# Expert matrices requested per matrix instead of per chunk, and one matmul per norm sum replaced by a VectorE add

**Trace summary.** How to read it: one execution, slowest core, us unless ns; L and a number is a source line. 1 busy time by engine, 2 the same in 40 slices (tenths; PEclk the granted TensorE clock), 3 DMA queues, 4 the chain that set the end, 5 groups by cost and what they waited for, 6 DMA issues and landing times.

```text
span 2414.3 us, 41765 instructions; the slowest of 8 cores (2396.1 to 2414.3 us)
## 1 busy us (share of the span) xinstructions
PE 2050.6 (85%) x15449; PEld 1457.8 (60%) x15449; DVE 943.1 (39%) x2392; ACT 832.5 (34%) x1107; POOL 243.4 (10%) x300
## 2 busy tenths in 40 slices
PE   5899999999999999998886179878686787877877
PEld 3577777777777777777442057656464555555542
DVE  5454444545454554533454732322031222222216
ACT  5445455555645455566455010000000000000005
POOL 0000000000000000010000012111111111211103
PEclk9999999999999999999997579989898998988988
DMA  9789697979889797889988949999999999999898
GB/s 245 163 114 114 108 122 113 111 109 118 111 114 114 106 122 115 106 148 108 164 219 173 158 97 245 224 243 233 242 233 238 229 228 244 231 235 214 215 271 311
DMA packets 65639, 423.09 MB, mean 175 GB/s; under 512 B 10242, under 2 KB 10788, under 8 KB 37284
## 3 DMA queue, kind: packets, MB, share of 16 engines
q0 software_dynamic: 29952, 242.51, 67.7%
q1 hardware_dynamic: 34128, 177.22, 22.3%
q10 hardware_dynamic: 1364, 0.70, 0.1%
HBM read 593.68 MB, written 158.33 MB: 311 GB/s over the span
## 4 chain that ended last, share of the span: by engine, by line
PE 64%; DMA 16%; DVE 6%; another core or an unknown queue 4%; ACT 3%; issue 3%; DVEq 2%; ACTq 1%; SPq 0%; POOL 0%; POOLq 0%
PE pA L711 20%; PE pS L631 9%; PE pF L665 8%; PE pY L1321 7%; DMA s_w1c<-w 6%; PE pG L1306 5%; PE pV L1306 5%; DMA s_w2c<-sc_w 4%; PE pF L678 4%; DMA s_w2c<-w 2%; DMA s_w1c<-sc_w 2%; DVE s_oh L1246 1%; PE pF L530 1%; PE pH L510 1%
## 5 line engine op out<-in xcount | busy, mean ns | idle before, releaser
L817 ACT ACTIVATE s_et<-pS,s_bias 128x1024 bf16<-128x1024 f32 x512 | 569.8, 1114 | 462.3 <-PE pS L631 458.9
L711 PE MATMUL pA<-s_v,s_et 128*128 128x257 bf16 x4096 | 546.7, 274 | 17.8 <-DVE s_oc L736 7.9
L711 PEld LDWEIGHTS pA<-s_v,s_et 128*128 128x128 bf16 x4096 | 388.9, 98 | 132.4 <-issue 59.8
L1358 ACT ACTIVATE s_gs<-pG 128x512 bf16<-128x512 f32 x128 | 76.4, 597 | 846.7 <-PE pG L1306 846.7
L1306 PE MATMUL pG<-s_xgT,s_w1c 128*128 128x256 bf16 x2048 | 256.4, 288 | 107.1 <-DMA s_w1c<-w 88.6
L631 PE MATMUL pS<-s_qt,s_kt 128*128 128x256 bf16 x2048 | 307.4, 273 | 3.8 <-ACT s_et L817 2.0
L1306 PEld LDWEIGHTS pG<-s_xgT,s_w1c 128*128 128x128 bf16 x2048 | 209.8, 103 | 146.5 <-issue 111.9
L1321 PE MATMUL pY<-s_w3c,s_hb 128*128 128x512 bf16 x1024 | 261.0, 413 | 32.3 <-DMA s_w3c<-w 32.3
L1390 DVE TENSOR_TENSOR s_hb<-pV,s_gs 128x512 bf16<-128x512 f32 x128 | 88.4, 691 | 460.6 <-PE pV L1306 459.7
L1306 PE MATMUL pV<-s_xgT,s_w2c 128*128 128x256 bf16 x2048 | 239.2, 276 | 22.9 <-DMA s_w2c<-w 22.9
L1306 PEld LDWEIGHTS pV<-s_xgT,s_w2c 128*128 128x128 bf16 x2048 | 202.1, 99 | 65.3 <-issue 29.4
(11 more groups left out here) (235 smaller groups left out, 1646.6 us busy)
## 6 DMA issues: line engine op xcount, KB each, us to landing
sc_w<-w POOLq DMA_DIRECT2D x108, 1024.0 KB, 13.3
s_w1c<-sc_w SPq DMA_DIRECT2D x36, 1024.0 KB, 25.5
s_w2c<-sc_w SPq DMA_DIRECT2D x36, 1024.0 KB, 33.7
s_w3c<-sc_w SPq DMA_DIRECT2D x36, 1024.0 KB, 40.6
s_w1c<-w POOLq DMA_DIRECT2D x28, 1024.0 KB, 41.2
s_w2c<-w POOLq DMA_DIRECT2D x28, 1024.0 KB, 57.0
s_w3c<-w POOLq DMA_DIRECT2D x28, 1024.0 KB, 59.6
s_xstage<-x SPq DMA_DIRECT2D x16, 512.0 KB, 8.2
```

The source lines that it names most:

```text
L711: ins = t.matmul(pA[qt][:, 0:257], s_et[q % 4][:, i * 256 + qt * 128: i * 256 + qt * 128 + 128], s_v[h % 2][:, kt * 257:(kt + 1) * 257], s ...
L817: s.activation(s_et[q % 4][:], pS[q % 2][:], AF.Exp, bias=s_bias[:, h % 2:h % 2 + 1], scale=SCALING).then_inc(exp_s, 1)
L1358: s.activation(s_gs[c % 2][:, k * 512:(k + 1) * 512], pG[k][:], AF.Silu).then_inc(silu_s, 1)
```

**Old kernel.**

| what | value |
|---|---|
| time, median of 3 runs | 2420.44 us (2419.39 to 2425.7) |
| the profiled execution: its time; span of the slowest core | 2416.14 us; 2414.3 us (core 7) |
| TensorE matmul busy | 2050.6 us (85%) |
| VectorE / ScalarE / GpSimd busy | 943.1 us (39%) / 832.5 us (34%) / 243.4 us (10%) |
| mean granted TensorE clock over the cores | 0.928 to 0.936 |
| chain that ended last | TensorE 64%, DMA 16%, VectorE 6% |
| s_w1c from the float32 matrices, request to landing, median | 41.2 us (28 loads) |
| s_w1c from the cast copies, request to landing, median | 25.5 us (36 loads) |

**Task.**

```python
# attention, per head: Q1, Q2, K1, K2 of 128 columns each, V of 256
A1 = einsum('bhqd,bhkd->bhqk', Q1, K1) * scaling
A2 = einsum('bhqd,bhkd->bhqk', Q2, K2) * scaling
attn = softmax(A1) - lam * softmax(A2)
O = einsum('bhqk,bhkd->bhqd', attn, V)      # then RMS norm, scale, output product
...
x = x + layernorm(attention(layernorm(x)))
# experts: 16 experts, each takes its top 256 tokens of the row
gate  = silu(einsum('becd,edf->becf', expert_inputs, w1))     # 1024 -> 2048
value = einsum('becd,edf->becf', expert_inputs, w2)
out   = einsum('becf,efd->becd', gate * value, w3)            # 2048 -> 1024
# out is weighted and added back to its tokens
x = x + layernorm(experts(layernorm(x)))
```

**Modification.** The column sum of squares takes one matmul over the sum of both halves; VectorE adds the halves beforehand. In the expert stage each matrix waits for the last use of its own place: w1 for the gate product (`gate_t`), w2 for the value product (`val_t`), w3 for the down product (`y_t`), on both queues. The waits of the last 8 chunks for the chunk before are taken out, except one: the copies of chunk 62 wait until the second matrix of chunk 61, the last that is not cast beforehand, has landed.

```diff
     def norm_tensor(t, slot):
-        for et in range(2):
-            ins = t.matmul(pF[1][0:1, :], s_oc_b[:], s_sq[:, slot * 1024 + et * 512: slot * 1024 + (et + 1) * 512],
-                           start=(et == 0), stop=(et == 1))
-        ins.then_inc(nm_t, 1)
+        t.matmul(pF[1][0:1, :], s_oc_b[:], s_sq[:, slot * 1024 + 512: slot * 1024 + 1024],
+                 start=True, stop=True).then_inc(nm_t, 1)
...
-        v.tensor_mul(s_sq[:, slot * 1024 + et * 512: slot * 1024 + (et + 1) * 512], dst, dst).then_inc(sq_v, 1)
+        ins = v.tensor_mul(s_sq[:, slot * 1024 + et * 512: slot * 1024 + (et + 1) * 512], dst, dst)
+        if et:
+
+            v.drain()
+            ins = v.tensor_add(s_sq[:, slot * 1024 + 512: slot * 1024 + 1024],
+                               s_sq[:, slot * 1024 + 512: slot * 1024 + 1024], s_sq[:, slot * 1024: slot * 1024 + 512])
+        ins.then_inc(sq_v, 1)
...
     def load_chunk(g, c):
+
+        if c >= RING:
+            g.wait_ge(gate_t, 2 * (c - RING + 1))
+        load_w1(g, c)
+        if c >= RING:
+            g.wait_ge(val_t, 2 * (c - RING + 1))
+        load_w2(g, c)
         if c >= RING:
             g.wait_ge(y_t, c - RING + 1)
-        load_w1(g, c)
-        load_w2(g, c)
         load_w3(g, c)
...
     def ffn_sync(y):
         for n, c in enumerate(CAST):
-            y.wait_ge(y_t, c - RING + 1)
-            if c >= IN_ORDER and c - 1 not in CAST:
+
+            if c - 1 == LAST_WAY:
                 second_there(y, c - 1)
             for i in range(3):
                 y.wait_ge(cast_out[i], 16 * (n + 1))
+            y.wait_ge(gate_t, 2 * (c - RING + 1))
             y.dma_start(s_w1c[c % RING][:], sc_w[0].ap()[c]).then_inc(w1b_in[c % RING], 16)
+            y.wait_ge(val_t, 2 * (c - RING + 1))
             y.dma_start(s_w2c[c % RING][:], sc_w[1].ap()[c]).then_inc(w2b_in[c % RING], 16)
+            y.wait_ge(y_t, c - RING + 1)
             y.dma_start(s_w3c[c % RING][:], sc_w[2].ap()[c]).then_inc(w3b_in[c % RING], 16)
 
-
-    IN_ORDER = NCH - 8
+    LAST_WAY = max(c for c in range(NCH) if c not in CAST)
...
             if c not in CAST:
-                if c >= IN_ORDER and c - 1 in CAST:
-                    second_there(g, c - 1)
                 load_chunk(g, c)
```

**Forecast.** Attention was taken as bound by TensorE, the expert stage by its transfers. Gains of 12 + 9 + 4 = 25 us off 2420.4 gave 2396 us, range 2382 to 2412.

**Outcome.** The kernel now needs 0.91% less time.

The changed kernel takes 2399.2 us (median of 4 executions, 2397.36 to 2404.35) against 2420.44 us: ratio 0.9909, 95% interval 0.9891 to 0.9926, 21 us less. The profiled execution took 2399.53 us, 16.6 us less than the profiled one of before; its slowest core, core 0, has a span of 2396.4 us.

What follows compares the result with a forecast made beforehand.

Steps and rivals of the forecast that it cites:

- The strongest way to a slower kernel: Near the end, without ordering waits: two 20 us stalls with only the attention gain, 2448 us; slower was given 0.05.
- The failing step: Attention: VectorE, busy about half the time, takes drain and add; sums used at least three steps later; 12 us gain.
- 12 + 9 + 4 = 25 us: Gains forecast: 12 us from attention's column sums, 9 us at the expert stage's start, 4 us near its end.

Runs made afterwards that it cites:

- all requests alone: Kernel before with only the changed weight requests, ordering waits gone as in the change, two matmuls per column sum; ratio 0.9946, 2405.5 us.
- sums alone: Kernel before with only the column-sum change, one matmul and the add on VectorE, all weight requests as before; ratio 0.9974, 2412.3 us.
- sums without the add: Kernel before with one matmul per column sum, no drain or add, first half's squares left out, requests as before; ratio 0.9960, 2408.9 us.

**Why the prediction was right, and which terms were off.**

**The main cause is the start of the expert stage.** The forecast was that DMA, idle for the 20 us in which TensorE does its first expert products, would start its stream about 12 us earlier, for a gain of 9 us. The mechanism was right: the first request for a matrix into a used ring place left 13.6 us earlier (6.6 instead of 20.2 us after the first gate product), and idle DMA time in the first 30 us of the stage fell from 21.7 to 8.6 us (means of cores). With the early requests for chunks 5 to 9 alone, everything else as before, idle DMA time fell to 8.2 us and the kernel took 15.0 us less (ratio 0.9938, 0.9925 to 0.9951), which is no less than with all the new requests (13.1 us) and most of what the whole change gave (21 us). The size was somewhat too small: the stretch up to chunk 16 became 10 to 12 us shorter.

Where the expert stage gained and lost can be read chunk by chunk. The table is worked out from the starts of the first gate products (mean of 8 cores of one execution of each kernel, us, with a standard error of 0.4 to 1.6 us):

| from, to | before | whole change | all requests alone | requests of chunks 5 to 9 alone | sums alone | sums without the add |
|---|---|---|---|---|---|---|
| chunk 0 to 16 | 196.6 | 186.7 | 184.7 | 184.2 | 197.2 | 195.8 |
| chunk 16 to 56 | 620.8 | 623.3 | 625.2 | 621.4 | 620.1 | 620.0 |
| chunk 56 to the last product of the residual sum | 164.2 | 158.6 | 159.7 | 165.2 | 164.9 | 165.0 |

Kernels that ask for the matrices of a stretch in the same way agree within about 3 us in it.

**The middle lost a little where the forecast put nothing.** The forecast was that earlier requests there only lengthen the queue. DMA is busy throughout there, before (shares of 1.00 to 1.03 from 1460 to 2180 us of core 7) and after (1.01). From chunk 16 to 56 the two kernels with early requests took 623.3 and 625.2 us, the four without them 620.0 to 621.4 us: early requests cost some 2 to 5 us here, 3.6 us between the means. Why they cost time is not shown. Both kinds of load share the DMA engines whichever engine issues them, as the Trainium skill, "DMA: Bandwidth & Descriptors", Issuing engines are not separate DMA queues, states; this trace agrees in so far as the share stays near 1 of the 16 engines with loads of both queues under way, and no run times one queue alone.

**The last chunks gave what was forecast, and the feared stall came once.** The forecast put 4 us on the ordering waits near the end, from 8 us of idle DMA. From chunk 56 to the end the two kernels without these waits took 158.6 and 159.7 us, the four with them 164.2 to 165.2 us: 4.5 to 6.6 us less. About half of it lies in the stage and half behind its last down product (50.2 and 51.3 us instead of 53.0 to 54.5 us). In the two faster kernels the last chunks are also asked for earlier, and no run has one without the other, so how much of this the ordering waits are worth is not shown. The strongest way to a slower kernel was told as two stalls of 20 us, in which a late chunk's first matrix lands behind matrices needed later. One such stall came: TensorE waits 14.5 us for the first matrix of chunk 58 (mean of cores, 12.1 to 17.5 us). On core 7 this matrix was asked for at 2194.0 us and landed at 2257.2 us, behind all six of chunks 59 and 60, which were asked for later (from 2200.9 us on) and landed from 2219.7 to 2256.4 us. It cost nothing on balance, because the waits of before at chunks 58, 59, 61 and 62, 16.6 us together, are gone. That the kernel with the early requests of chunks 5 to 9 alone is as fast as the one with all requests (0.9938 against 0.9946, intervals overlapping) is thus a loss in the middle against a gain at the end.

**The column sums gave half of what was forecast.** The forecast was 12 us, from 56 matmuls in attention at 0.236 us; the price was nearly right, 0.217 us measured, 12.2 us over 56. With one matmul and no add, attention fell by 10.7 us (where the other 1.5 us went is not shown); with the add, by 5.2 us, and the time by 6.3 us (ratio 0.9974). So the drain and the add on VectorE cost 5.5 us of attention, although VectorE is busy only half of the time. The failing step was that the add is harmless because each sum is used three steps later. The sum was indeed never late, but in two steps of each head the next thing behind the add in VectorE's program is the scaled attention output, which TensorE needs two steps later and which had been ready only just in time: it begins 0.50 us later with the add, and 0.16 us of that was to spare (times of one such place on core 7). These steps grew by 327 and 361 ns, 0.69 us per head, 4.8 us over 7 heads; steps that turn an output with no add ahead of it did not grow (1549 ns with and without). The trace names 2.6 us of the 4.8 us as waits for that tile (14 waits beyond the long one at the end).

That a 512-column matmul costs 217 ns where TensorE is full also fits the Trainium skill, "TensorE: Matmul & The Clock Gate", Wait — 56ns, not 53.3ns?, which gives 215.7 ns from start to start at 2.4 GHz; here the granted clock was 1.00 in the stretch from 100 to 1030 us of core 7, before and after.

**The sum.** Forecast 12 + 9 + 4 = 25 us; measured 21 us, of which the parts alone give 6.3 + 13.1 = 19.4 us. In the two traces of before and after the terms are 5.5 us for attention, 9.9 us for the start, 2.5 us lost in the middle and 5.6 us for the last chunks, 18.5 us together. That the total came out so near the forecast is in part luck: the column sums were put at twice their worth, the start and the last chunks somewhat too low, and the middle's loss at nothing.

Open: how the 10 us of the expert stage split into shorter waits and shorter work of TensorE is not shown. Its waits for DMA fell only from 156.2 to 152.6 us (mean of cores) and its busy time, whose ends are modelled, by 6.3 us with the same products; but with the sums alone, where the stage is as long as before, they were 162.2 us and 6.5 us less, so the split between the two changes by as much from one execution to another.

**What to carry to other kernels.**

In a stage that transfers bind, look for the stretch in which the transfer engines are idle while the first products run, and let the first requests go as soon as their own place is free; inside a full queue earlier requests brought nothing here and cost a few microseconds. Two effects of opposite sign can hide in one unchanged time: before a part is called worthless, compare the stretch in which it acts (here chunk by chunk) in all kernels that have it and all that do not. When work moves from a full engine to a half-busy one, ask not only who uses the result but what stands right behind the new instruction on that engine, and whether that was just in time.

**What was not expected of the hardware.**

A step whose input came late by what the trace calls 0.19 us (2.6 us over 14 waits) took 0.33 to 0.36 us longer: the named waits undercount what a late tile costs TensorE here by almost half. In one such place on core 7 the turn of the output began 0.16 us ahead of the modelled end of the matmuls before it when its input was ready, and 0.17 us behind that end with the add; the trace counts only the second part as idle. And an add of 128 x 512 in bf16, 0.426 us on VectorE and 64 of them (27 us in all), cost with its drain 5.5 us of attention in an engine that has half of its time free. And of two queues that fill the same transfer engines, one delivered a matrix 63 us after its request while the other delivered six that were asked for later.
